# Routing twice in a mixture-of-experts block: gate weights stored inside the rows, one-hot tables of 16-bit numbers

## The chip, the cores and the metric

The kernel runs on one core of one Trainium2 chip. The metric is device time in microseconds (us), the median of several executions; the profile is one further execution of the same program.

## The reference

The input x has 64 sequences of 32 tokens with 256 channels (N = 2048 rows). Three blocks are added to it in turn: a cross attention to a context, a recurrent block whose mixture of experts routes each row to 2 of 8 small experts, and a second mixture of 8 larger experts in which each expert takes at most 512 rows. Only the second mixture is needed in detail:

```python
def _L0_ffn_ref(x, Wr, br, W1, b1, W2, b2):
    xf = x.reshape(N, C)                                  # layernorm is taken before
    topv, topi = jax.lax.top_k(xf @ Wr + br, K)           # K = 2 of E = 8
    gates = jax.nn.softmax(topv, axis=-1)
    cap = int(N * K / E * CAP_FACTOR)                     # 512
    sel = jax.nn.one_hot(topi, E, dtype=jnp.int32).sum(1)
    rank = jnp.cumsum(sel, axis=0) - sel
    keep = (sel > 0) & (rank < cap)
    ...
    buf = jnp.full((E, cap), N).at[eid, rank_c].set(tok, mode='drop')
    h = jax.nn.gelu(jnp.einsum('ecd,edh->ech', xpad[buf], W1) + b1, approximate=False)
    out = jnp.einsum('ech,ehd->ecd', h, W2) + b2          # times the gate, added to its row
```

## The kernel before, in words

Each stage is a block of its own: an instruction stream for each engine (TensorE, VectorE, ScalarE, GpSimd and SyncE, in the rows PE, DVE, ACT, POOL and SP), and the next block begins when every engine has come to the end of this one. Semaphores order the engines inside a block. SP issues most transfers, all into one queue; POOL issues the gathers and scatters of rows.

**A routing** (`route_phase`) is run twice, as `r1_` for the first mixture and as `r2_` for the second. A partition holds 16 rows (T), each with two copies (M2 = 32). DVE works out for each copy a slot in a list sorted by expert: the number of a tile of 128 slots (39 tiles at most in `r1_`, 32 in `r2_`) and the place in it. The list is inverted by a product: `in_tile` is the one-hot of the tile, `at_slot` that of the place, `values` holds `in_tile` twice, once multiplied on ACT by a number of the partition and once on DVE by the number of the copy, and PE sums 32 products of one `at_slot` (stationary) and one `values` (moving), eight for each of four `at_slot` instructions. From the sum, `inv`, DVE makes `source` and `target`, and POOL gathers rows by `source`. The one-hots are written as bf16, but compared from f32 tiles and f32 tables.

**The second router** (`second_router_phase`) loads the 2048 rows into `x2` with four transfers, measures them, turns them, makes logits, and finds the two largest. ACT also normalises all 16 tiles of rows here (`normalise_rows`, L1572), and SP writes them in four parts (`write_rows`, L1576) into `rows2`, whose rows have 258 numbers: 256 channels and two gate weights.

**The second routing** then has SP load the weights of experts 0 and 1 (two transfers of 1024 KB each). ACT issues one transfer that puts the two weights behind each row (L1801). POOL waits for the four parts of rows, for `source` and for that transfer before it gathers the 512 rows of expert 0. ACT splits the weights of expert 0 into a high part; a low part follows on DVE.

**The second experts** (`second_experts_phase`): PE turns the gathered rows, and from there on each expert is 48 and 96 products (L2558, L2574). When expert 0's rows are turned (`t_ready`), SP writes all of x into the output (L2512, 2048 KB) and loads expert 2. POOL gathers expert 1, makes the weights of expert 0, and waits for that write of the output (`out_written`); only then come, for each expert e, in this order: scatter of e-1, gather of e+2, the weights of e+1 (`choose_weights`), and the low parts of e+1 (`rest_w1` L2645 and `rest_w2` L2651). PE needs `rest_w1` of an expert before its first product.

**The first experts** (`first_experts_phase`) follow the first routing. ACT ends that routing with the high parts of the first weights (`first_high_parts`, up to the activation at L2824) and opens the next block with two more (L1940, L1944) before it can take the first gathered rows.

Of the kernel before, what the change touches and what calls it, by code (L numbers as in the profile page):

```python
# [7 lines left out]
I32 = mybir.dt.int32  # L8
U32 = mybir.dt.uint32
# [757 lines left out]

def constants():
# [12 lines left out]
            np.tile(P * np.arange(T) - (np.arange(T) == 0), (P, 1)), np.tile(np.arange(J1), (P, 1)), np.tile(p, (P, 1)),  # L781
            (P - p)[:, None], (2 * p)[:, None], np.tile(np.arange(2 * T), (P, 1))], axis=1).astype(np.float32),
# [448 lines left out]
def self_attention_phase(nc, w, rc, nT, sg, r_all, alpha, xb, stats, idle, ws, base, base_added, retired):  # L1231
# [4 lines left out]
    with ExitStack() as st:  # L1236
# [195 lines left out]
        def _(dve):  # L1432
# [70 lines left out]
         ("tiles", J1), ("low", P), ("p1", 1), ("p2", 1), ("copies", 2 * T))  # L1503
# [47 lines left out]
NG, GT = 4, T // 4  # L1551
NH, HT = 2, T // 2
# [17 lines left out]
def normalise_rows(act, xh, x, shift, rs, tiles, ready):  # L1570
    for t in tiles:
        act.activation(xh[:, t, :], x[:, t, :], ACT.Identity, bias=shift[:, t:t + 1], scale=rs[:, t:t + 1]).then_inc(ready, 1)  # L1572
# [163 lines left out]
def route_phase(nc, pre, rc, top, sel, sel_ready, weight, te, source, target, place_of, lg, capped, load, opening, early_work, scalar_work, gather,  # L1736
                rows=None, first=None):
# [7 lines left out]
    with ExitStack() as st:  # L1745
        p = Mem(nc, st)

        def sb(name, shape, dt=F32):
            return p.sb(pre + name, shape, dt)

        prefix, ones, reset, start, limit = [rc[n] for n in ("prefix", "ones", "reset", "first", "limit")]
        steps, tiles, lows, p1, copies = [rc[n] for n in ("steps", "tiles", "low", "p1", "copies")]
# [5 lines left out]
        slot, tile, place = sb("slot", [P, T, 2]), sb("tile", [P, M2]), sb("place", [P, M2])  # L1758
# [7 lines left out]
        inv = p.ps(pre + "inv", [P, 2, J])  # L1766
        step = p.sem(pre + "step")
# [9 lines left out]
        weight_ready = p.sem(pre + "weight_ready")  # L1777
        weight_written = p.sem(pre + "weight_written")
# [12 lines left out]

        @block.scalar
        def _(act):
# [4 lines left out]
            if capped:  # L1798
                act.activation(z[:], z[:], ACT.Exp).then_inc(exp_out, 1)
                act.wait_ge(weight_ready, 1)  # L1800
                act.dma_start(rows.rearrange("(p t) d -> p t d", p=P)[:, :, D:D + 2], weight[:]).then_inc(weight_written, 16)  # L1801
            else:
# [3 lines left out]
                early_work(act)  # L1806
            act.wait_ge(tile_ready, 1)
            act.activation(values[:, :, 0, :], in_tile[:], ACT.Copy, scale=p1[:, 0:1]).then_inc(v0_ready, 1)
# [3 lines left out]
        def _(pe):  # L1812
# [7 lines left out]
            for m in range(M2):  # L1820
                if m % (T // 2) == 0:
                    pe.wait_ge(at_ready, m // (T // 2) + 1)
                mm = pe.matmul(inv[:].rearrange("p a j -> p (a j)"), at_slot[:, m, :],
                               values[:, m].rearrange("p a j -> p (a j)"), start=(m == 0), stop=(m == M2 - 1))
# [3 lines left out]
        def _(dve):  # L1828
# [36 lines left out]
            for c in range(2):  # L1865
# [6 lines left out]
            dve.tensor_tensor(in_tile[:], tile[:].unsqueeze(2).to_broadcast([P, M2, J]),  # L1872
                              tiles[:, 0:J].unsqueeze(1).to_broadcast([P, M2, J]), ALU.is_equal).then_inc(tile_ready, 1)
            link(dve.scalar_tensor_tensor(out=place[:], in0=tile[:], scalar=-float(P), in1=flat, op0=ALU.mult, op1=ALU.add))
            dve.wait_ge(tile_ready, 1)
            dve.tensor_tensor(values[:, :, 1, :], in_tile[:], copies[:].unsqueeze(2).to_broadcast([P, M2, J]),
                              ALU.mult).then_inc(v1_ready, 1)
            for c in range(4):
                part = slice(T // 2 * c, T // 2 * c + T // 2)
                dve.tensor_tensor(at_slot[:, part], lows[:].unsqueeze(1).to_broadcast([P, T // 2, P]),  # L1880
                                  place[:, part].unsqueeze(2).to_broadcast([P, T // 2, P]), ALU.is_equal).then_inc(at_ready, 1)
# [338 lines left out]
def second_router_phase(nc, io, rc, eps, base, x2, rows, xa, xb, rows_written, top, sel, sel_ready):  # L2220
# [5 lines left out]
    with ExitStack() as st:  # L2226
# [3 lines left out]
        xh = xa[:].rearrange("p k (t d) -> p (k t) d", d=D)  # L2230
# [5 lines left out]
        rs = p.sb("cr_rs", [P, T])  # L2236
        tmp = p.sb("cr_tmp", [P, T])
        shift = p.sb("cr_shift", [P, T])
# [16 lines left out]
        xa_ready = p.sem("cr_xa_ready")  # L2255
# [8 lines left out]
        def _(sp):  # L2264
# [12 lines left out]
        def _(act):  # L2277
# [5 lines left out]
            def normalise(i):  # L2283
                normalise_rows(act, xh, x2, shift, rs, range(GT * i, GT * i + GT), xa_ready)
# [154 lines left out]
def second_experts_phase(nc, io, rc, rows, x2, source, target, first, b):  # L2439
# [15 lines left out]
    with ExitStack() as st:  # L2455
# [49 lines left out]
        def _(sp):  # L2505
# [5 lines left out]
            sp.wait_ge(t_ready, 2)  # L2511
            sp.dma_start(io["out"].rearrange("(t p) d -> p t d", p=P), x2[:]).then_inc(out_written, 16)  # L2512
# [229 lines left out]
def build_program(nc, io):  # L2742
    with ExitStack() as st:
# [13 lines left out]
        weight2 = m.sb("weight2", [P, T, 2])  # L2757
# [150 lines left out]
```

## Time and profile before

| | |
|---|---|
| median of 3 runs | 1207.54 us (1205.43 to 1208.26) |
| profiled execution | 1203.84 us, of which the span of the trace is 1202.1 us |
| busy, share of the span | PE 89%, PEld 81%, POOL 67%, DVE 64%, ACT 55% |
| mean granted clock of TensorE | 0.95 of full |
| the second experts, from PE's first product to the end | 1013.43 to 1202.1 us |

Busy shares are means over stages with different limits. PE is busy through most of the span, but in the two routings, near 735 and 990 us, it is nearly idle, and the time of those stages is that of a chain over DVE, ACT and the transfers.

### The profile page before, as it was taken

What the parts mean: (1) busy time and instruction counts of PE and PEld (TensorE: products, weight loads), DVE (VectorE), ACT (ScalarE), POOL (GpSimd) and SP (SyncE); (2) the same over time, 40 slices, a digit from 0 to 9 for tenths busy, and PEclk for the clock granted to TensorE, in tenths of its full rate; (3) what the DMA queues carried; (4) which work ended last, traced back from release to release, by engine and by line L of the source; (5) the groups of instructions that cost most, each with busy time, mean ns of one, the idle gap of its engine ahead of it and who ended that gap; (6) DMA issues with size and microseconds to landing.
All of it is one profiled execution on the core that took longest, in us unless ns stands there. A gap on an engine that the chain in (4) does not pass through costs nothing. (4 is left out here: it accounts for less than half of the span.)

```text
span 1202.1 us, 27579 instructions
## 1 busy us (share of the span) xinstructions
PE 1075.3 (89%) x8152; PEld 969.1 (81%) x8153; DVE 774.9 (64%) x2325; ACT 656.2 (55%) x1517; POOL 803.1 (67%) x841
## 2 busy tenths in 40 slices
PE   5999999999999999779799973899999834999998
PEld 3799999999999999668677752778888623899897
DVE  7566666666666666665456648966666566655664
ACT  2555655656556555153466757766666453554451
POOL 2687777777777778144678841787777503899895
PEclk9999999999999999889899986999999965999999
DMA  5211111121121111288000042133333257635610
GB/s 152 70 56 52 56 53 52 57 70 52 54 69 55 57 53 43 88 228 314 1 1 0 0 79 76 32 51 50 52 51 51 40 181 221 181 107 118 163 37 10
DMA packets 72147, 94.27 MB, mean 78 GB/s; under 512 B 14828, under 2 KB 52160, under 8 KB 72096
## 3 DMA queue, kind: packets, MB, share of 16 engines
q1 hardware_dynamic: 54000, 73.01, 18.9%
q0 software_dynamic: 16032, 20.62, 10.5%
q8 instruction: 26, 0.43, 0.1%
q10 hardware_dynamic: 2064, 0.02, 0.1%
q14 instruction: 25, 0.20, 0.1%
HBM read 73.69 MB, written 22.18 MB: 80 GB/s over the span
## 5 line engine op out<-in xcount | busy, mean ns | idle before, releaser
L1914 POOL DMA_INDIRECT e_x<-rows,source x71 | 75.1, 1057 | 95.9 <-DMA rows<-weight 37.4
L122 POOL TENSOR_TENSOR xa_qbd<-qs,xw_c_mask8s 128x512 fp32r<-128x512 f32 x128 | 131.5, 1048 | 6.1 <-POOLq L133 3.8
L511 PE MATMUL xa_ob<-xa_v,xa_pT 128*128 128x65 f32 x1024 | 133.4, 273 | 0.2 <-DVE xa_pT L702 0.2
L632 ACT ACTIVATE xa_kT<-xa_kvp,xw_bk 128x258 fp32r<-128x258 f32 x128 | 60.8, 476 | 129.1 <-PE xa_kvp L465 121.9
L649 ACT ACTIVATE xa_pr<-xa_pr,xa_nm 128x257 f32<-128x257 f32 x256 | 109.6, 499 | 35.2 <-DVE xa_nm L698 35.1
L511 PEld LDWEIGHTS xa_ob<-xa_v,xa_pT 128*128 128x128 f32 x1024 | 124.8, 192 | 0.3 <-DVE xa_pT L702 0.3
L691 DVE TENSOR_SCALAR_CACHE_REDUCE xa_pr<-xa_sc 128x257 f32<-128x257 f32 x256 | 98.1, 421 | 22.3 <-PE xa_sc L491 22.3
L594 POOL TENSOR_TENSOR xa_ol<-xa_om,xa_tl 128x256 f32<-128x256 f32 x64 | 47.1, 737 | 78.6 <-DVE xa_rinv L719 78.5
L1919 POOL DMA_INDIRECT base<-e_y,place x39 | 71.8, 1842 | 35.7 <-DVE e_y L2202 21.4
L2558 PE MATMUL e_hb<-e_xTs,e_w1s 128*128 128x512 f32 x384 | 92.0, 400 | 1.9 <-issue 1.9
L2612 ACT ACTIVATE e_h<-e_hb,rc_F_b 128x512 f32<-128x512 f32 x64 | 44.0, 688 | 89.3 <-PE e_hb L2558 89.3
L702 DVE TENSOR_SCALAR xa_pT<-xa_ptp 128x512 f32<-128x512 f32 x128 | 87.7, 685 | 6.5 <-PE xa_ptp L500 2.8
L2574 PE MATMUL e_yb<-e_w2s,e_hTs 128*128 128x256 f32 x768 | 89.1, 277 | 0.0
L2558 PEld LDWEIGHTS e_hb<-e_xTs,e_w1s 128*128 128x128 f32 x384 | 73.5, 193 | 18.1 <-issue 2.3
L2574 PEld LDWEIGHTS e_yb<-e_w2s,e_hTs 128*128 128x128 f32 x768 | 87.8, 188 | 0.1
L711 DVE TENSOR_TENSOR xa_total<-xa_ob,xa_plast 128x4 f32<-128x4 f32 x64 | 10.4, 162 | 119.0 <-PE xa_ob L511 119.0
L127 POOL TENSOR_TENSOR xa_cs<-xa_ctx,xa_cs 128x514 fp32r<-128x514 f32 x64 | 82.6, 1291 | 5.4 <-PE xa_sc L491 5.4
L1367 POOL TENSOR_TENSOR xs_oT<-sa_qkT,aw_c_mask 128x512 f32<-128x512 f32 x64 | 65.0, 1047 | 23.4 <-ACT sa_qkT L1410 23.4
L500 PE MATMUL xa_ptp<-xw_c_ident,xa_pr 128*128 128x128 f32 x512 | 76.8, 272 | 1.9 <-DVE xa_pT L702 1.9
L489 PE MATMUL xa_sc<-xa_kT,xa_qbd 128*128 128x258 f32 x256 | 77.8, 304 | 0.0
L491 PE MATMUL xa_sc<-xa_kT,xa_qbd 128*128 128x258 f32 x256 | 72.1, 282 | 0.0
L490 PE MATMUL xa_sc<-xa_kT,xa_qbd 128*128 128x258 f32 x256 | 72.1, 282 | 0.0
(371 smaller groups left out, 3284.7 us busy)
## 6 DMA issues: line engine op xcount, KB each, us to landing
e_w<-in_F_W SPq DMA_DIRECT2D x16, 1024.0 KB, 8.8
w<-in_W SPq DMA_DIRECT2D x24, 512.0 KB, 10.0
xa_ctx<-in_ctxT SPq DMA_DIRECT2D x32, 257.0 KB, 3.1
xa_ctx<-in_ctxT SPq DMA_DIRECT2D x64, 128.5 KB, 3.1
xa_vb<-vlx SPq DMA_DIRECT2D x64, 128.0 KB
rows<-xs_oT SPq DMA_DIRECT2D x8, 512.0 KB, 3.7
xs_oT<-in_x SPq DMA_DIRECT2D x4, 512.0 KB, 6.0
base<-xs_oT SPq DMA_DIRECT2D x4, 512.0 KB, 3.1
```

The source lines that it names most:

```text
L122: pool.tensor_tensor(dst, src, msk, ALU.mult).then_inc(o["q_ready"], 1)
L127: pool.tensor_tensor(o["cs"][:, par, 1, :, 0:S], o["ctx"][:, slot, :, par, :], o["cs"][:, par, 0, :, 0:S], ALU.subtract).then_inc(o["cr_re ...
L489: pe.matmul(out, qbd[:, par, 0, g, :], kT[:, par, 0, h, :], start=True, stop=False)
L490: pe.matmul(out, qbd[:, par, 0, g, :], kT[:, par, 1, h, :], start=False, stop=False)
L500: mm = pe.transpose(ptp[:, c:c + P], pr[:, par, g, P * t:P * t + P], ident[:])
L511: mm = pe.matmul(ob[:, 65 * g:65 * g + 65], pT[:, par, g, t, :], v[:, vs, t, g, :], start=(g == 0 and t == 0), stop=(g == G - 1 and t == 1 ...
L649: act.activation(pr[:, par, g, :], pr[:, par, g, :], ACT.Exp, bias=nm[:, par, g:g + 1], scale=-1.0).then_inc(exp_ready, 1)
L691: dve.tensor_scalar(pr[:, par, g, :], sc[:, g, 0:S], CLAMP, None, ALU.min, ALU.min, accum_out=mx[:, par, g:g + 1]).then_inc(clip_ready, 1)
L702: dve.tensor_scalar(pT[:, par, 2 * h:2 * h + 2].rearrange("p g t c -> p (g t c)"), ptp[:], 1.0, None, ALU.min).then_inc(pT_ready, 1)
L1914: return pool.indirect_dma_start(out=out, out_offset=None, in_=rows, in_offset=bass.IndirectOffsetOnAxis(ap=index, axis=0))
L2558: mm = pe.matmul(hb[:, f % HB, :], w1s[:, a, k, P * f:P * f + P], xTs[:, b, k, :], start=(n == 0), stop=(n == 5))
L2574: mm = pe.matmul(yb[:, s % 2, 0:D], hTs[:, a, f, P * s:P * s + P], w2s[:, par, b, f, :], start=(f == 0 and (a, b) == (0, 0)), stop=(f == M ...
```

## The change

Four things are changed.

1. **One-hots.** A new input `c_hot` (2304 numbers of 16 bits for each partition) holds the tables that are compared, already repeated. Each routing loads it as the first transfer of SP's block. `tile` and `place` become bf16, so all operands of `in_tile`, the second `values` and `at_slot` have 16 bits, and the copies become the innermost dimension. PE then reads `at_slot` with a step of 8 numbers (16 bytes) and `values` with a step of 32 (64 bytes).
2. **Gate weights with the rows.** The second router's normalised rows lie in SBUF with 258 numbers each (`xh2`). DVE writes the weights straight into them, and rows and weights go out together in four transfers of 516 KB. The transfer L1801 and POOL's wait for it are gone.
3. **Half of the normalising moves.** ACT normalises 8 tiles in the second router and 8 in the second routing, after its exponential. All four writes of rows move into the second routing, into SP's queue behind the load of expert 0.
4. **Expert 1's weights** are loaded in the second experts' block, when expert 0's rows are turned, ahead of the write of the output.

```diff
+        "c_hot": halves(np.concatenate([np.repeat(np.arange(P), HG), np.repeat(np.arange(J1), 2 * T), np.arange(2 * T)])),
...
-        in_tile = sb("in_tile", [P, M2, J], BF16)
-        at_slot = sb("at_slot", [P, M2, P], BF16)
-        values = sb("values", [P, M2, 2, J], BF16)
+        in_tile = sb("in_tile", [P, J, M2], BF16)
+        at_slot = sb("at_slot", [P, M2 // HG, P, HG], BF16)
+        values = sb("values", [P, 2, J, M2], BF16)
...
         @block.sync
         def _(sp):
+            sp.dma_start(hot[:], hot_table).then_inc(hot_loaded, 16)
             load(sp)
...
             pool.wait_ge(source_ready, 1)
-            if capped:
-                pool.wait_ge(weight_written, 16)
             gather(pool)
...
                 act.activation(z[:], z[:], ACT.Exp).then_inc(exp_out, 1)
-                act.wait_ge(weight_ready, 1)
-                act.dma_start(rows.rearrange("(p t) d -> p t d", p=P)[:, :, D:D + 2], weight[:]).then_inc(weight_written, 16)
...
-                early_work(act)
+            early_work(act)
...
-                mm = pe.matmul(inv[:].rearrange("p a j -> p (a j)"), at_slot[:, m, :],
-                               values[:, m].rearrange("p a j -> p (a j)"), start=(m == 0), stop=(m == M2 - 1))
+                mm = pe.matmul(inv[:].rearrange("p a j -> p (a j)"), at_slot[:, m // HG, :, m % HG],
+                               values[:, :, :, m].rearrange("p a j -> p (a j)"), start=(m == 0), stop=(m == M2 - 1))
...
+            dve.wait_ge(hot_loaded, 16)
+            dve.tensor_tensor(in_tile[:], tiles_of, tile[:].unsqueeze(1).to_broadcast([P, J, M2]), ALU.is_equal).then_inc(tile_ready, 1)
...
+            for c in range(M2 // HG):
+                dve.tensor_tensor(at_slot[:, c], lows, place[:, HG * c:HG * c + HG].unsqueeze(1).to_broadcast([P, P, HG]),
+                                  ALU.is_equal).then_inc(at_ready, 1)
...
-            for i in range(NG):
-                sp.wait_ge(xa_ready, GT * i + GT)
-                write_rows(sp, rows, xh, i, rows_written)
...
-            act.wait_ge(shift_ready, 1)
-            normalise(0)
             root(1)
             store_logits(2)
             store_logits(3)
+            act.wait_ge(shift_ready, 1)
+            normalise(0)
             normalise(1)
-            act.wait_ge(shift_ready, 2)
-            normalise(2)
-            normalise(3)
             act.activation(spare[:], eps[:], ACT.Exp)
...
             sp.wait_ge(t_ready, 2)
+            load_second_experts(sp, io, w, w_loaded, 1, 1)
             sp.dma_start(io["out"].rearrange("(t p) d -> p t d", p=P), x2[:]).then_inc(out_written, 16)
...
+        def write_second_rows(sp):
+
+            load_second_experts(sp, io, e2["w"], e2["w_loaded"], 0, 0)
+            sp.wait_ge(weight2_ready, 1)
+            for i in range(NG):
+                sp.wait_ge(xh2_ready, GT * i + GT)
+                sp.dma_start(rows2.rearrange("(p t) d -> p t d", p=P)[:, GT * i:GT * i + GT, :],
+                             xh2[:, GT * i:GT * i + GT, :]).then_inc(rows2_written, 16)
```

## Rows read from the trace of the kernel before

**Rows 1.** Chain that ended last: start, us, what.

```profile
1013.43 13.94 PE e_hb L2558 x48
```

**Rows 2.** Timeline, second router's end: start, us, engine, line, operation [idle before <-releaser].

```profile
978.56 6.00 ACT L1572 ACTIVATE xs_oT<-xs_oT,cr_shift,cr_rs 128x256 f32<-128x256 f32 x12
...
983.59 0.29 DVE L1543 TENSOR_TENSOR sel<-sel 128x128 f32<-128x128 f32 x1
...
985.87 0.20 ACT L2314 ACTIVATE cr_spare<-eps 128x1 f32<-128x1 f32 x1
986.38 0.37 SPq L2411 DMA_DIRECT2D e_w<-in_F_W  x1
```

**Rows 3.** Timeline, second routing.

```profile
987.67 0.66 ACTq L1801 DMA_DIRECT2D rows<-weight  x1
...
991.23 1.23 DVE L1872 TENSOR_TENSOR r_in_tile<-r_tile,rc_route 128x1024 bf16<-128x1024 f32 x1
...
999.51 0.18 DVE L1891 TENSOR_SCALAR source<-target 128x32 int32<-128x32 int32 x1
...
1002.13 1.03 POOL L1914 DMA_INDIRECT e_x<-rows,source  x1 [37.42 <-DMA rows<-weight]
```

**Rows 4.** DMA issues, windows of one issue each: size, us to landing.

```profile
xs_oT<-base SPq DMA_DIRECT2D x1, 512.0 KB, 4.1
...
rows<-weight ACTq DMA_DIRECT2D x1, 16.0 KB, 13.7
...
rows<-xs_oT SPq DMA_DIRECT2D x1, 512.0 KB, 2.6
...
out_x<-xs_oT SPq DMA_DIRECT2D x1, 2048.0 KB, 11.2
```

**Rows 5.** Windows, stretches of heavy transfers: busy us, clock, DMA share, GB/s.

```profile
992.50:999.70 7.20, 2.41 (x32) 1.80 (x32) 6.39 (x9) 5.24 (x6) 0.00 (x0) 0.50 1.10 367
...
1013.00:1018.00 5.00, 4.57 (x11) 3.65 (x12) 1.21 (x3) 0.69 (x1) 1.51 (x4) 0.50 1.06 345
```

**Rows 6.** Timeline, first routing and the start of the first experts.

```profile
734.35 1.46 DVE L1872 TENSOR_TENSOR r_in_tile<-r_tile,rc_route 128x1248 bf16<-128x1248 f32 x1
...
735.85 1.38 ACT L1808 ACTIVATE r_values<-r_in_tile,rc_route 128x1248 bf16<-128x1248 bf16 x1
...
737.33 4.62 DVE L1880 TENSOR_TENSOR r_at_slot<-rc_route,r_place 128x1024 bf16<-128x1024 f32 x4
...
742.01 0.70 PE L1823 MATMUL r_inv<-r_values,r_at_slot 128*128 128x78 bf16 x8 [0.43 <-DVE r_at_slot L1880]
...
743.26 0.20 ACT L2824 ACTIVATE alpha<-r_all 128x1 f32<-128x1 f32 x1
...
744.71 0.39 DVE L1910 TENSOR_SCALAR place<-place 128x39 int32<-128x39 int32 x1
...
745.69 1.06 ACT L1940 ACTIVATE e_w1h<-w 128x1024 fp32r<-128x1024 f32 x1 [2.23 <-PEq L1745]
```

**Rows 7.** Timeline, second experts: POOL's wait and low parts, PE's second and seventh expert.

```profile
1022.93 0.98 POOL L1914 DMA_INDIRECT e_x<-rows,source  x1 [8.25 <-DMA out_x<-xs_oT]
...
1030.71 4.79 POOL L2645 TENSOR_TENSOR e_w1s<-e_w,e_w1s 128x1024 fp32r<-128x1024 f32 x2 [1.38 <-ACT e_w1s L2588]
...
1038.97 11.15 PE L2558 MATMUL e_hb<-e_xTs,e_w1s 128*128 128x512 f32 x48
...
1147.15 4.75 POOL L2645 TENSOR_TENSOR e_w1s<-e_w,e_w1s 128x1024 fp32r<-128x1024 f32 x2
...
1152.79 11.16 PE L2558 MATMUL e_hb<-e_xTs,e_w1s 128*128 128x512 f32 x48
```

**Rows 8.** Groups by line and shape, 925 to 1030 us: count, busy us, mean ns.

```profile
L2716 DVE TENSOR_TENSOR e_hTs<-e_h,e_hTs 128x512 fp32r<-128x512 f32 x8 | 5.5, 693 | 0.3
...
L1876 DVE TENSOR_TENSOR r_values<-r_in_tile,rc_route 128x1024 bf16<-128x1024 bf16 x1 | 1.2, 1225 | 0.0
...
L1866 DVE TENSOR_TENSOR r_v<-sel,r_rank 128x128 f32<-128x128 f32 x2 | 0.7, 374 | 0.1
```

More of the change, by code:

```diff
@@ L765, in _, with halves @@
             dve.wait_ge(mean_stored, 1)
+def halves(v):
+    return np.tile((v.astype(np.float32).view(np.uint32) >> 16).astype(np.uint16), (P, 1))
 def constants():
@@ L1502 @@
 ROUTE = (("prefix", P), ("ones", P), ("reset", P), ("iota", E), ("first", E), ("limit", E), ("steps", T),
-         ("tiles", J1), ("low", P), ("p1", 1), ("p2", 1), ("copies", 2 * T))
+         ("tiles", J1), ("p1", 1), ("p2", 1))
 def routing_constants(io, m):
@@ L1551 @@
 NG, GT = 4, T // 4
+HG = T // 2
 NH, HT = 2, T // 2
@@ L1571, in normalise_rows @@
     for t in tiles:
-        act.activation(xh[:, t, :], x[:, t, :], ACT.Identity, bias=shift[:, t:t + 1], scale=rs[:, t:t + 1]).then_inc(ready, 1)
+        act.activation(xh[:, t, 0:D], x[:, t, :], ACT.Identity, bias=shift[:, t:t + 1], scale=rs[:, t:t + 1]).then_inc(ready, 1)
 def write_rows(sp, rows, xh, i, written):
@@ L1733, in _, with route_phase @@
             mark_two(dve, link, ix, ixf, iota, sel, sel_ready)
-def route_phase(nc, pre, rc, top, sel, sel_ready, weight, te, source, target, place_of, lg, capped, load, opening, early_work, scalar_work, gather,
-                rows=None, first=None):
+def route_phase(nc, hot_table, pre, rc, top, sel, sel_ready, weight, te, source, target, place_of, lg, capped, load, opening, early_work, scalar_work, gather,
+                weight_ready=None, first=None):
     J, M2 = J2 if capped else J1, 2 * T
@@ L1751, in route_phase @@
         prefix, ones, reset, start, limit = [rc[n] for n in ("prefix", "ones", "reset", "first", "limit")]
-        steps, tiles, lows, p1, copies = [rc[n] for n in ("steps", "tiles", "low", "p1", "copies")]
+        steps, tiles, p1 = [rc[n] for n in ("steps", "tiles", "p1")]
         z, t1 = sb("z", [P, T]), sb("t1", [P, T])
@@ L1805, in _ @@
                 act.activation(weight[:, :, 1], z[:], ACT.Exp).then_inc(exp_out, 1)
-                early_work(act)
+            early_work(act)
             act.wait_ge(tile_ready, 1)
-            act.activation(values[:, :, 0, :], in_tile[:], ACT.Copy, scale=p1[:, 0:1]).then_inc(v0_ready, 1)
+            act.activation(values[:, 0], in_tile[:], ACT.Copy, scale=p1[:, 0:1]).then_inc(v0_ready, 1)
             scalar_work(act)
@@ L1871, in _ @@
             link(dve.tensor_copy(tile[:], tile_i[:]))
-            dve.tensor_tensor(in_tile[:], tile[:].unsqueeze(2).to_broadcast([P, M2, J]),
-                              tiles[:, 0:J].unsqueeze(1).to_broadcast([P, M2, J]), ALU.is_equal).then_inc(tile_ready, 1)
+            dve.wait_ge(hot_loaded, 16)
+            dve.tensor_tensor(in_tile[:], tiles_of, tile[:].unsqueeze(1).to_broadcast([P, J, M2]), ALU.is_equal).then_inc(tile_ready, 1)
             link(dve.scalar_tensor_tensor(out=place[:], in0=tile[:], scalar=-float(P), in1=flat, op0=ALU.mult, op1=ALU.add))
             dve.wait_ge(tile_ready, 1)
[L1876 to L1881, printed above, removed]
+            dve.tensor_tensor(values[:, 1], in_tile[:], copies.unsqueeze(1).to_broadcast([P, J, M2]), ALU.mult).then_inc(v1_ready, 1)
+            for c in range(M2 // HG):
+                dve.tensor_tensor(at_slot[:, c], lows, place[:, HG * c:HG * c + HG].unsqueeze(1).to_broadcast([P, P, HG]),
+                                  ALU.is_equal).then_inc(at_ready, 1)
             if not capped:
@@ L2283, in normalise @@
             def normalise(i):
-                normalise_rows(act, xh, x2, shift, rs, range(GT * i, GT * i + GT), xa_ready)
+                normalise_rows(act, xh, x2, shift, rs, range(GT * i, GT * i + GT), xh_ready)
             def store_turned(i):
```

44 lines of the change are left out of this document (23 added, 21 removed).

## Prediction

> **What bounds the kernel now.** I read the chain that ended last first. From the first product of the second experts at 1013.43 us to the end it is PE, expert after expert [rows 1]. So whatever brings that product forward shortens the kernel by as much, as long as nothing then holds PE up. I went back from there along the timeline.
>
> In the second routing, POOL's first gather starts at 1002.13 although `source` is ready at 999.51 + 0.18 = 999.69. The row names what it waited for: the transfer of gate weights, issued at 987.67 and landed 13.7 later, at 1001.37 [rows 3, 4]. It is 16 KB, but it ends with the 4 MB of expert weights beside it. The first limit of this stage is thus the drain of the transfers and the second, 1.7 us behind, the chain over DVE.
>
> One block earlier, DVE is done at 983.59 + 0.29 = 983.88, ACT at 985.87 + 0.20 = 986.07, and the next block's first work is at 986.38 [rows 2]. ACT, with its 16 normalisations, ends that block.
>
> In the first routing DVE ends at 744.71 + 0.39 = 745.10 and ACT at 743.26 + 0.20 = 743.46, and the next block begins at 745.69 [rows 6]. DVE ends it, with 1.64 us over ACT.
>
> The last place is the second experts. POOL waits for the write of the output until 1022.93. It then gathers and waits 1.38 us for ACT, and from 1030.71 on it works through: the low parts of expert 1 start there, those of expert 6 at 1147.15, five experts on, 23.3 us each [rows 7]. PE's period in the same stretch is (1152.79 - 1038.97) / 5 = 22.8 [rows 7]. POOL is the slower one and eats up its lead: expert 6's low part is done at 1147.15 + 4.75 = 1151.90, only 0.89 before PE starts on it [rows 7]. That PE never waits for it now is luck of 0.89 us.
>
> **The first routing: -1.75 us.** Six DVE instructions per routing get operands of 16 bits alone. No row shows such an instruction. One with two 16-bit tiles and an f32 table takes 1225 ns for 1024 elements, and f32 takes 693 ns for 512 [rows 8], so the bounds are 1.22 us (no gain) and 0.69 us (two elements where there was one). I take 0.69, since operand size is all that tells the new form from the old one. By the Trainium skill ("VectorE: DVE Perf Modes", the perf-mode tier table) `tensor_tensor` in bf16 runs at twice its f32 rate, which would be the same 0.69; no run here shows it yet.
>
> From `in_tile` at 734.35 to the end of the four `at_slot` at 737.33 + 4.62 = 741.95 it is 7.6 us now [rows 6]; with halves it is about 4.1, which puts the end at 738.5. PE comes later than that: it also needs the `values` from ACT, which is busy until 735.85 and ends them at 735.85 + 1.38 = 737.23 as before [rows 6]. Four groups of eight at 0.70 end at 740.0. Now DVE ends 745.10 - 742.71 = 2.4 after PE, so it would end at 742.4. ACT's work is unchanged, and its 743.46 then sets the block's end. The next block opened 0.31 after the last engine in one case and 0.59 in the other [rows 2, 6], so at 743.8 to 744.05 in place of 745.69: a gain of 1.65 to 1.9. ACT opens that block with two instructions of 1.06 [rows 6] before it can take the gathered rows, so all of it is kept. If the 16-bit form gains nothing, this is 0.
>
> PE reads with steps of 16 and 64 bytes. The nearest row is DVE with one f32 operand at a step of 64 bytes: 374 ns [rows 8] where 128 elements otherwise take 290 [rows 2], 1.28 times as long. With that, PE's four groups take 3.6 and DVE ends at 743.2, still under ACT's 743.46. The bound above (more than 1.28) is a rival below.
>
> The new table is 0.59 MB. It is issued as the block begins. A load of 512 KB on an idle queue landed after 4.1 us [rows 4]; `in_tile` is 4.85 us into the second routing [rows 2, 3] and further into the first, where ACT's 8 normalisations and the ranks lie ahead. So it costs nothing there; in the second it is late by a few tenths at worst, and DVE has slack.
>
> **The second routing: -2.1 us.** Twelve normalisations took 6.00 [rows 2]; moving 8 takes 4.0 from ACT in the router, which then ends near 982; DVE's 983.88 ends the block, and the next one opens 2.19 earlier, at 984.19. DVE's chain moves with it, and `source` comes at 997.5 at the latest. ACT's other 8 normalisations take 4.0 after its exponential and end about when `in_tile`, which moves to 991.23 - 2.19 = 989.04 [rows 3], starts; the `values` on ACT wait for nothing more.
>
> The gather now waits for rows. In SP's queue lie, in order, the table (0.59 MB), expert 0 (2.10) and the rows (2.11): 4.80 MB, at the 367 GB/s at which expert weights ran [rows 5], 13.1 us. Around the bytes, a 512 KB load takes 4.1 - 1.4 = 2.7 us more and a 512 KB write 2.6 - 1.4 = 1.2 [rows 4]; this begins with a load and ends with a write, so I take 2.0. Rows land at 984.19 + 13.1 + 2.0 = 999.3. The gather followed 0.76 after the landing before [rows 3, 4]: 1000.05 against 1002.13. At 1.2 around the bytes the gain is 2.9; at 2.7 and 345 GB/s [rows 5] it is 0.6. What leaves the path is the slow little transfer; what comes on it is 2.11 MB of rows, in place of the 2.10 MB of expert 1.
>
> **The second experts: +3.4 us.** Those 2.10 MB are not gone. They go out ahead of the write of the output, on the same queue, and take 2.10 / 0.367 = 5.7 us. POOL's wait ends that much later relative to the rest. The 1.38 us that it then waited for ACT absorb a part, so its low parts are late by 4.3. As POOL has no idle time from there to expert 6, PE finds expert 6's low part 4.3 - 0.89 = 3.4 late, and all of that stays to the end. ACT itself needs expert 1's weights only after expert 0's first products, which end at 1013.43 + 13.94 = 1027.37 [rows 1], and by then they have landed. Bounds: 345 GB/s gives 3.8. Below, the output's 11.2 us [rows 4] are 4.3 more than its 5.7 + 1.2; if that vanishes behind the longer queue, the delay falls to 1.4 and costs nothing.
>
> **Sum.** -1.75 - 2.1 + 3.4 = -0.45. The profiled execution took 1203.84 us (span 1202.1, 1.7 around it), so 1203.4; against the median of 1207.54, 3.7 higher than that execution, 1207.1. A change under 0.2% (2.4 us) can't be told from none here.
>
> **Rivals.**
>
> *The output's write is covered* (chance 0.20). Its landing moves by less than 2.3 us, POOL keeps its lead, and both gains stay: -3.85, 1203.7. For it: the 4.3 us unexplained in its landing. Against: one queue, the bytes ahead of it are real. It counts as faster from a delay under 3.7.
>
> *Rows are written at the output's pace* (0.17, slower). The output is the only long write in the trace, 2048 KB in 11.2 us on an idle queue [rows 4]. If the 2.11 MB of rows need the same 10 us behind expert 0, which lands at 984.19 + 7.3 + 2.7 = 994.2, the gather starts near 1005.0, 2.8 later than before, and the sum is -1.75 + 2.8 + 3.4 = +4.45: 1212.0. Against: 512 KB pieces took 2.6. It decides from rows of about 8 us.
>
> *The 16-bit compare is no faster* (0.08): the first gain is 0, the second stays as rows set it; +1.3, 1208.8.
>
> *PE pays for its steps* (0.05, slower). If its groups take k times as long, DVE ends the first routing at 737.25 + 2.8k + 2.4: no gain from k = 1.95, slower in all from 2.4. At k = 3 the first routing loses 2.95, while the second's products still end no later than its rows; the sum is +4.25, 1211.8. The Trainium skill ("SBUF — State Buffer", the section "Door 1") has a rule for it: SBUF lines are 16 bytes, and each access that goes on to a new line pays; both of PE's operands would pay at every number. DVE's 374 ns agree that it costs something, not that it doubles.
>
> **How the numbers follow.** The forecast has 0.50: no measurable change, 1207.1, by itself between 1204.5 and 1210. Cases of both signs hold the rest, so the range goes from 1203.3, which takes in the covered write, to 1210.9, short of the full price of slow rows. Faster: 0.20 and 0.05 from the forecast's own lower bounds, 0.25. Slower: 0.17 + 0.05 and 0.01 from its upper ones, 0.23. The same: 0.52.
>
> **What would show it.** Right: `at_slot` near 0.69 us; the second router's block ended by DVE near 983.9 less the first gain; POOL's first gather released by the transfer of rows, about 3.85 earlier than 1002.13 in the span; POOL's wait for the output ending 5.7 later relative to PE's first product; PE stopping for `rest_w1` at the starts of experts 1 to 6 by about 3.4 in all. Wrong: no such stops (the first rival), a gather later than 1002 less the first gain (the second), `at_slot` at 1.22 (the third), or products of eight well over 0.9 (the fourth).

## Result and the profile after: slower by 0.36%

The changed kernel takes 1211.24 us (median of 20 runs, 1206.85 to 1216.45); the kernel before, timed beside it, 1206.92 (20 runs, 1203.39 to 1210.54). The ratio is 1.0036, 95% interval 1.0023 to 1.0049, that is 2.8 to 5.9 us more. The forecast was no measurable change, 1207.1.

The span of its profile is 1208.5 us. Each kernel was profiled a second time later (`before_again`, `after_again` below). The stages are bounded by single rows: DVE's first instruction of the first routing, ACT's first one in the first experts (L1940 before, L1947 after), POOL's first one in the second router, its first gather in the second routing, PE's first e_hb product, the end.

| stage, us | before, its second profile | after, its second profile | mean difference | predicted |
|---|---|---|---|---|
| first routing | 16.48, 16.47 | 15.28, 15.30 | -1.19 | -1.75 |
| first experts | 218.87, 219.95 | 222.02, 221.81 | +2.51 | 0 |
| second router to first gather | 37.57, 38.66 | 36.74, 35.86 | -1.82 | -2.1 |
| gather to first product | 11.30, 11.37 | 11.43, 11.41 | +0.08 | 0 |
| first product to the end | 188.67, 188.15 | 193.66, 193.86 | +5.35 | +3.4 |

The sum is +4.9, against the 4.3 that the runs show. What lies ahead of the first routing is the same code in every kernel here and took from 726 to 733 us in their profiles. That is more than the change moves, and is why stages are compared.

The first routing, answering to [rows 6], from the timeline (start, us, engine, line, operation [idle before <-releaser]):

```profile
736.18 2.49 DVE L1887 TENSOR_TENSOR r_at_slot<-r_hot,r_place 128x1024 bf16<-128x1024 bf16 x4
...
737.34 4.59 PE L1832 MATMUL r_inv<-r_values,r_at_slot 128*128 128x78 bf16 x32 [6.57 <-ACT r_values L1817]
...
742.04 0.20 DVE L1895 TENSOR_SCALAR r_copy<-r_inv 128x39 f32<-128x39 f32 x1 [2.29 <-PE r_inv L1832]
...
743.68 0.39 DVE L1917 TENSOR_SCALAR place<-place 128x39 int32<-128x39 int32 x1
...
744.65 1.06 ACT L1947 ACTIVATE e_w1h<-w 128x1024 fp32r<-128x1024 f32 x1 [1.10 <-PEq L1754]
```

The four `at_slot` take 2.49 in place of 4.62, 0.62 each in a row (the second `values` of the second routing, alone, 0.69, further down). PE then has all its operands and works without a pause, 4.59 us for 32 products, 143 ns each, where eight took 0.70 (88 ns each): its steps make a product 1.6 times as long. DVE waits 2.29 for PE, still ends the block, and the next one opens at 744.65 in place of 745.69. As the routing itself opened 0.16 later (729.37 against 729.21), its gain is 1.20.

Some 18 us later that gain is gone. Timeline and windows of the first experts (windows: busy us of PE, PEld, DVE, ACT, POOL with counts, then the granted clock, DMA share, GB/s):

```profile
760.04 2.88 PE L2113 MATMUL e_yb<-e_w2s,e_hTs 128*128 128x256 f32 x12 [2.38 <-issue]
```

```profile
757.00:760.00 3.00, 0.66 (x3) 0.19 (x1) 3.00 (x5) 2.97 (x7) 2.63 (x2) 1.00 0.10 22
760.00:763.00 3.00, 2.96 (x13) 2.99 (x14) 2.05 (x4) 1.72 (x2) 0.29 (x1) 0.51 0.07 22
763.00:766.00 3.00, 3.00 (x16) 2.49 (x16) 2.71 (x3) 0.90 (x3) 1.98 (x2) 0.92 0.04 3
```

PE idles 2.38 us before the first e_yb (the products that make an expert's output), and in the next window its clock is at half (0.51, 1.2 GHz), so the twelve products take 2.88 us. The same products and windows of the kernel before:

```profile
760.73 1.68 PE L2106 MATMUL e_yb<-e_w2s,e_hTs 128*128 128x256 f32 x12 [2.05 <-issue]
```

```profile
757.00:760.00 3.00, 1.68 (x9) 1.07 (x7) 3.00 (x4) 2.97 (x7) 2.70 (x2) 1.00 0.02 0
760.00:763.00 3.00, 2.27 (x16) 2.17 (x17) 3.00 (x6) 2.76 (x3) 1.81 (x2) 1.00 0.15 44
```

There the clock stays at 1.00, and the products take 1.68 after 2.05 of idle time. From the opening of the first experts to the end of this first e_yb it is 16.72 before and 18.27 after: 1.55 lost, more than the 1.20 gained.

The clock had also risen at another place of the work. Windows of 1 us, first of the kernel before, then of the one after:

```profile
752.00:753.00 1.00, 1.00 (x5) 0.80 (x4) 1.00 (x2) 0.81 (x1) 0.00 (x0) 0.51 0.11 16
753.00:754.00 1.00, 1.00 (x5) 0.82 (x5) 1.00 (x2) 0.94 (x3) 0.37 (x1) 1.00 0.00 0
```

```profile
752.00:753.00 1.00, 1.00 (x3) 0.76 (x3) 1.00 (x2) 0.96 (x3) 0.36 (x1) 0.50 0.00 0
753.00:754.00 1.00, 1.00 (x5) 0.51 (x3) 0.61 (x2) 0.94 (x3) 1.00 (x1) 0.88 0.00 0
```

It rises near 753.0 before and 753.2 after. From the opening of the first routing that is 23.8 and 23.9, the same; from the opening of the first experts, which came earlier, it is 7.3 and 8.6.

The second router's end and the second routing, answering to [rows 2, 3], from the timeline:

```profile
985.06 0.20 ACT L2311 ACTIVATE cr_spare<-eps 128x1 f32<-128x1 f32 x1
...
985.79 0.29 DVE L1550 TENSOR_TENSOR sel<-sel 128x128 f32<-128x128 f32 x1
...
986.43 0.33 SPq L1795 DMA_DIRECT2D r_hot<-in_c_hot  x1
...
992.11 0.69 DVE L1885 TENSOR_TENSOR r_values<-r_in_tile,r_hot 128x1024 bf16<-128x1024 bf16 x1
...
997.88 0.18 DVE L1898 TENSOR_SCALAR source<-target 128x32 int32<-128x32 int32 x1
...
1003.41 1.03 POOL L1921 DMA_INDIRECT e_x<-rows,source  x1 [36.59 <-ACTq L1754]
```

DVE ends the router now. `source` is ready 11.6 after the block opens (13.3 before), but the gather starts at 17.0. It follows the rows. The DMA issues, in windows of one issue each (size, us to landing), answering to [rows 4], are the last part of rows, issued at 990.9, and the output:

```profile
rows<-xs_oT SPq DMA_DIRECT2D x1, 516.0 KB, 11.7
...
out_x<-xs_oT SPq DMA_DIRECT2D x1, 2048.0 KB, 16.7
```

The rows land at 990.9 + 11.7 = 1002.6, 16.2 after the opening (15.4 in after's second profile), and the gather comes 0.8 later. The output lands 16.7 after its issue, 11.2 before. What that does to POOL and PE, timeline answering to [rows 7], the chain, and PE's group from 1030 us on (busy, mean ns, idle before it and its releaser):

```profile
1030.82 0.99 POOL L1921 DMA_INDIRECT e_x<-rows,source  x1 [14.84 <-DMA out_x<-xs_oT]
...
1036.17 4.74 POOL L2643 TENSOR_TENSOR e_w1s<-e_w,e_w1s 128x1024 fp32r<-128x1024 f32 x2
...
1154.14 4.75 POOL L2643 TENSOR_TENSOR e_w1s<-e_w,e_w1s 128x1024 fp32r<-128x1024 f32 x2
```

```profile
1014.84 13.39 PE e_hb L2556 x48
...
1061.99 2.39 POOL e_w1s L2643
1064.38 0.26 issue
1064.64 11.27 PE e_hb L2556 x48
...
1182.15 10.99 PE e_hb L2556 x48
1193.13 10.92 PE e_yb L2572 x96
```

```profile
L2556 PE MATMUL e_hb<-e_xTs,e_w1s 128*128 128x512 f32 x336 | 78.7, 393 | 4.0 <-POOL e_w1s L2643 4.0
```

POOL now stands in the chain at every expert from 1 to 6. Its wait for the output ends 15.98 after the first product (9.50 before), its first low part starts 21.33 after it (17.28), and from there it needs 23.6 us for an expert. PE stops for it six times, 4.0 us in all.

### The profile page after: what moved, and what is told of

Read it like the earlier page. It is cut to its first block and busy times, and to the rows that moved or that the text cites. A ratio compares the mean times of both kernels' runs of the same rounds, so it can differ in the third digit from the quotient of the medians.

```text
span 1208.5 us, 27583 instructions
## 1 busy us (share of the span) xinstructions
PE 1083.5 (90%) x8152; PEld 976.2 (81%) x8153; DVE 773.6 (64%) x2325; ACT 657.5 (54%) x1517; POOL 803.4 (66%) x841
## 3 DMA queue, kind: packets, MB, share of 16 engines
q0 software_dynamic: 16032, 20.62, 10.7%
## 6 DMA issues: line engine op xcount, KB each, us to landing
rows<-xs_oT SPq DMA_DIRECT2D x4, 516.0 KB, 11.6
```

## The experiments

Names with a_ are made from the kernel after, with b_ from the one before. The ratios are against the kernel before, run beside them on the same chip, in five rounds. The stages are those of the table above.

| kernel | first routing | first e_yb | first experts | router to gather | to product | to the end | ratio, 95% interval |
|---|---|---|---|---|---|---|---|
| a_out_first | 15.31 | 2.69 | 222.97 | 36.05 | 11.37 | 188.16 | 0.9988 (0.9968 to 1.0008) |
| a_e1_behind_rows | 15.29 | 2.90 | 221.90 | 37.11 | 11.36 | 187.97 | 0.9994 (0.9976 to 1.0012) |
| b_e1_late | 16.46 | 1.66 | 220.63 | 35.73 | 10.01 | 194.17 | 1.0003 (0.9986 to 1.0019) |
| b_half_ahead | 16.49 | 1.66 | 220.67 | 36.06 | 9.99 | 190.56 | 0.9993 (0.9977 to 1.0009) |
| b_out_first | 16.57 | 1.66 | 221.24 | 35.73 | 9.82 | 189.48 | 0.9965 (0.9944 to 0.9986) |
| b_onehots | 15.28 | 2.89 | 221.59 | 38.90 | 11.36 | 187.94 | 1.0010 (0.9993 to 1.0027) |
| a_copies_outer | 16.46 | 1.67 | 220.11 | 35.07 | 11.37 | 188.55 | 0.9966 (0.9943 to 0.9989) |
| a_warm | 15.29 | 2.04 | 221.60 | 37.39 | 11.41 | 188.83 | 0.9993 (0.9976 to 1.0010) |
| a_fill | 15.27 | 1.66 | 220.75 | 37.01 | 11.43 | 188.73 | 0.9995 (0.9979 to 1.0012) |
| b_onehots_out_first | 15.29 | 2.89 | 221.66 | 35.21 | 10.78 | 187.66 | 0.9980 (0.9963 to 0.9997) |
| best | 15.28 | 1.67 | 221.26 | 35.58 | 10.82 | 188.53 | 0.9983 (0.9966 to 1.0000) |

### Where expert 1's weights are loaded

**a_out_first.** 

```diff
-            load_second_experts(sp, io, w, w_loaded, 1, 1)
             sp.dma_start(io["out"].rearrange("(t p) d -> p t d", p=P), x2[:]).then_inc(out_written, 16)
+            load_second_experts(sp, io, w, w_loaded, 1, 1)
```

> The kernel after, with the write of the output put ahead of the load of expert 1 in the second experts' block (the two lines change places). Theory Q, the queue: the loss is made in the second experts, where 2.10 MB ahead of the output hold POOL up. POOL's wait for the output then ends 9 to 10.5 us after PE's first product (before 9.50, after 15.98), PE does not stop for the low parts at the starts of experts 1 to 6, from the first product to the end it is 188.7 to 190 (before 188.7, after 193.7), and the median falls from 1211 to about 1206. Rival F, the first experts: the loss is made between 745 and 962, where the 1.0 us won became 2.1 lost; the tail may get shorter, but the time stays near 1210, and the second router opens near 966.5 again. Rival L: expert 1's weights now land too late themselves (after the output, near 1030), ACT splits them late, POOL waits for ACT, and half of the stall stays: 1208.5.

Theory Q held: from the first product to the end it is 188.16, and the interval of the ratio lies below after's. Timeline of POOL:

```profile
1028.03 1.45 POOL L1921 DMA_INDIRECT e_x<-rows,source  x1 [9.50 <-DMA out_x<-xs_oT]
...
1034.18 2.42 POOL L2643 TENSOR_TENSOR e_w1s<-e_w,e_w1s 128x1024 fp32r<-128x1024 f32 x1
```

With the product at 1017.34, the wait ends 10.7 after it and the low part starts 16.84 after it. F is right that the first experts are long again (222.97), but not that the time stays.

**a_e1_behind_rows.**

```diff
                              xh2[:, GT * i:GT * i + GT, :]).then_inc(rows2_written, 16)
+            load_second_experts(sp, io, e2["w"], e2["w_loaded"], 1, 1)
...
-            load_second_experts(sp, io, w, w_loaded, 1, 1)
```

> The kernel after, with expert 1's load moved back into the second routing, as the last transfer of SP's queue behind the rows. Theory Q: the rows land as after (16 us into the routing), the output's write is issued with nothing ahead, POOL's wait ends 9 to 10.5 us after the first product, no stall of PE, and the median is about 1206. Rival C, contention: the load runs from 1002.5 to 1008.5 beside the gathers of expert 0; if they pay for it, the first product comes 13 or more after the first gather (after 11.43), and the median is 1207.5 or more. Rival F: near 1210, since the loss lies in the first experts.

No stall either (187.97), and no contention: the product comes 11.36 after the gather, so rival C fell as a mechanism. The median, 1208.33, is 2 above the 1206 of theory Q and inside the range that rival C gave. Beside a before of 1207.96 its ratio can't be told from a_out_first's.

**b_e1_late.**

```diff
-                    lambda sp: [load_second_experts(sp, io, e2["w"], e2["w_loaded"], e, e) for e in range(2)],
+                    lambda sp: load_second_experts(sp, io, e2["w"], e2["w_loaded"], 0, 0),
...
+            load_second_experts(sp, io, w, w_loaded, 1, 1)
             sp.dma_start(io["out"].rearrange("(t p) d -> p t d", p=P), x2[:]).then_inc(out_written, 16)
```

> The kernel before with one part of the change alone: expert 1's load taken out of the second routing and put into the second experts ahead of the output's write. Theory Q: the transfer of gate weights lands with expert 0's weights, about 5 us earlier than at 1001.37, so the gather follows source, near 1000.3, 1.8 earlier than 1002.13; the tail from the first product to the end grows from 188.7 to 193 or 194; together 1209 to 1210.5. Rival H: the write of the output is hidden, the tail stays at 188.7, and the median falls to about 1205.

The tail grows to 194.17 by this edit alone, so rival H fell. The gain in the second routing is larger than I took it: the gather follows `source`, and the product comes 10.0 after the gather, not 11.3.

**b_half_ahead.** As b_e1_late, with expert 1's two transfers on either side of the output's write.

> b_e1_late with half the dose: of expert 1's weights only the first transfer (1.05 MB) lies ahead of the write of the output, the second behind it. By the reckoning of theory Q POOL's wait ends 2.9 us later relative to the first product (1.05 MB at 367 GB/s), the 1.38 that it then waited for ACT absorb a part, so its first low part is 1.5 late, and the 0.89 of slack at expert 6 leave 0.6 at the end: the tail is 189 to 190 (188.7 with nothing ahead, 194.2 with all of it). A rival without thresholds, where every byte ahead counts alike: half of 5.5, the tail is 191.4.

190.56 lies between the two forecasts. Measured against b_out_first (below), in which the product comes equally early, half the bytes make POOL's wait end 2.2 later, the first low part 0.7, the end 1.1; all of them (b_e1_late) 5.7, 4.2 and 4.7. Half the dose costs a quarter: the cost does not grow evenly with the bytes. Over six profiles one relation fits, the start of POOL's first low part after PE's first product against the tail:

| a_out_first | before | b_out_first | b_half_ahead | after | b_e1_late |
|---|---|---|---|---|---|
| 16.84, 188.16 | 17.28, 188.67 | 17.72, 189.48 | 18.41, 190.56 | 21.33, 193.66 | 21.88, 194.17 |

At 17.5 us and less the tail is 188 to 189; above, each us of delay costs about 1.1. The other nine profiles agree: in eight the low part starts at 15.9 to 17.5 and the tail is 187.7 to 188.8, and in after's second one they are 21.6 and 193.9.

**b_out_first.** As b_e1_late, with the load behind the write.

> The kernel before with expert 1's load alone moved: out of the second routing, and in the second experts behind the write of the output. Nothing of the one-hots or of the rows is changed. Theory Q: the tail from first product to end is 188 to 189 as before, and the second routing keeps what it won with the load ahead of the output, the gather released by source 13.6 us after the block opens (before 15.75) and the first product 10 to 11.4 later; 1203.5 to 1205, about 2 to 4 less than before. Rival L: expert 1's weights land too late, the tail is 191 or more and the time that of before or above.

```profile
999.44 0.18 DVE L1891 TENSOR_SCALAR source<-target 128x32 int32<-128x32 int32 x1
...
999.90 1.03 POOL L1914 DMA_INDIRECT e_x<-rows,source  x1 [35.58 <-DVE source L1891]
...
1027.44 4.78 POOL L2646 TENSOR_TENSOR e_w1s<-e_w,e_w1s 128x1024 fp32r<-128x1024 f32 x2 [1.37 <-ACT e_w1s L2589]
```

One load moved, and nothing else of the change, makes a kernel that beats both: 0.9965, 1202.64, below the 1203.5 to 1205 expected. Without the 2.10 MB beside it the 16 KB transfer lands 9.4 after its issue in place of 13.7, before `source`. POOL waits 1.37 for ACT as before, so the late load is hidden. The tail is 0.8 longer than before's: the product comes 1.5 earlier after the gather, and PE now stops for POOL twice, 0.6 each, ahead of experts 5 and 6. That is the small slack which the prediction found.

### What the one-hots gain and lose

**b_onehots.** The hunks of the one-hots alone, from the diff ahead of the prediction, put on the kernel before.

> The kernel before with the 16-bit one-hots alone, in both routings. Theory Q: the first routing wins 1.0 to 1.2 us and keeps about half of it; the second routing loses up to 1.6, since the 0.59 MB table lies ahead of 4.2 MB of weights with which the 16 KB transfer ends; 1206.5 to 1208. Rival F: the shorter first routing brings the first experts out of step each time, with a product at half clock near 760 and more scatters of 2.3 us in place of 1.6, and the second router opens 2 later than before: 1209.5 to 1211.

The first routing wins 1.2, the first e_yb takes 2.89, and the gather is released by the 16 KB transfer again, 16.66 after the opening (15.75 and 16.06 in the two profiles of before), with the table's 0.59 MB ahead of it. Both expected losses are there. The median, 1208.52, lies between the two forecasts, and the interval of its ratio reaches into both.

**a_copies_outer.** a_out_first with a compact table and the old layout:

```diff
-        in_tile = sb("in_tile", [P, J, M2], BF16)
-        at_slot = sb("at_slot", [P, M2 // HG, P, HG], BF16)
-        values = sb("values", [P, 2, J, M2], BF16)
+        in_tile = sb("in_tile", [P, M2, J], BF16)
+        at_slot = sb("at_slot", [P, M2, P], BF16)
+        values = sb("values", [P, M2, 2, J], BF16)
...
-                dve.tensor_tensor(at_slot[:, c], lows, place[:, HG * c:HG * c + HG].unsqueeze(1).to_broadcast([P, P, HG]),
+                dve.tensor_tensor(at_slot[:, HG * c:HG * c + HG], lows.unsqueeze(1).to_broadcast([P, HG, P]),
+                                  place[:, HG * c:HG * c + HG].unsqueeze(2).to_broadcast([P, HG, P]),
```

> a_out_first with the one-hots still of 16-bit numbers alone but in the old layout, copies outermost: the compared number is read with step 0 in the innermost dimension, and PE reads both operands without steps. Two questions. Is the 0.69 us of DVE bound to the layout? Theory: operand size alone decides, 0.69 again; rival: an innermost step of 0 undoes it, 1.1 to 1.25. And what do PE's steps cost? Groups of eight products at 0.70 (first routing) in place of 1.15, so that PE ends 1.5 to 1.9 earlier where DVE is as fast. For the clock: if the late rise of PE's clock in the first experts comes from the time at which the routing's products end, it stays (rise 4.3 us or more after the first e_ab product, the first e_yb at 2.9); if it comes from their being spread by the steps, it goes (rise 3.3 after, e_yb at 1.67). Median 1205 to 1208.

```profile
740.45 4.63 DVE L1888 TENSOR_TENSOR r_at_slot<-r_hot,r_place 128x1024 bf16<-128x1024 bf16 x4
...
743.99 0.70 PE L1833 MATMUL r_inv<-r_values,r_at_slot 128*128 128x78 bf16 x8 [0.43 <-DVE r_at_slot L1888]
```

My theory fell and the rival held: 16-bit operands with an innermost step of 0 take 1.16 each, as f32 did. PE's groups are back at 0.70, so the steps are what cost it 1.6 times. And the clock is well again: e_yb 1.67, 16.71 from the opening to its end. That does not decide between the two reasons in the expectation, since with the slow compare the routing is as long as before. The kernel is at 0.9966, 1203.24, below the 1205 to 1208 expected, although its one-hots gain nothing; its table is small, and its gather comes 1.0 earlier than a_out_first's.

**a_warm.**

```diff
             mm.then_inc(inv_ready, 1)
+            if not capped:
+                for _ in range(4):
+                    pe.matmul(pb[:, 0, :], at_slot[:, 0].rearrange("p j m -> p (j m)")[:, 0:P],
+                              at_slot[:, 0].rearrange("p j m -> p (j m)")[:, 0:512], start=True, stop=True)
...
+            def fill(n):
+                for _ in range(n):
+                    pe.matmul(hb[:, 0, :], ident[:], ident[:], start=True, stop=True)
+
+            fill(3)
             turn_x(0, 0)
+            fill(4)
             tiles(pe, step, 1)
```

> a_out_first with products on PE that nobody reads: four of 512 columns behind the inverting products of the first routing, three ahead of the first turned rows of the first experts and four behind them. They fill PE's idle time from about 742 to 748.6. Theory K, the clock: what the first routing wins is lost because PE's clock rises 4.3 to 4.6 us after the first e_ab product (before 3.3), the first e_yb is 0.35 late, PE idles 2.4 in place of 2.04 and the clock falls back for 3 us (e_yb 2.9 in place of 1.67). With PE kept busy the clock is up before the first e_ab product or soon after, e_yb takes 1.67, and from the first experts' opening to its end it is 16.7 or less (18.25 in the kernels with the new one-hots): 1.5 us less than a_out_first in the profile. Rival: the late e_yb is a matter of DVE's order, not of the clock; then 18.2 stays.

Half right. The clock rises 5.6 after the opening (8.6 in after, 7.3 in before), and the first e_yb ends at 16.78, nearly as expected. But the clock falls all the same near 763.0, in the middle of it, and stays at half until 766.4; e_yb takes 2.04, not 1.67, and the first experts take 221.60. This one settles no more than that the time of the rise hangs on what PE did before.

**a_fill.**

```diff
+                if static(j) and j == 1:
+                    for _ in range(8):
+                        pe.matmul(yb[:, 0:P], ident[:], ident[:], start=True, stop=True)
                 if there(j, 1):
                     pe.wait_ge(hh_ready, j)
```

> a_out_first with eight products of 128 columns on PE, into the bank of the first e_yb and read by nobody, in the 2.0 to 2.4 us that PE waits before it. Theory K: the clock falls back after that idle stretch; with the products in it the clock stays at full, the first e_yb takes 1.67, and from the opening of the first experts to its end it is 17.0 to 17.3 (18.25 in a_out_first, 16.7 in the kernels with the old one-hots), since the 0.35 by which e_yb starts late stays. Rival: the clock falls at that place whatever PE does; 2.7 to 2.9 and 18.2 again.

Windows of a_fill, across the place that holds the idle stretch elsewhere:

```profile
752.00:754.00 2.00, 2.00 (x14) 1.70 (x13) 2.00 (x3) 2.00 (x4) 1.30 (x2) 1.00 0.01 0
754.00:757.00 3.00, 2.16 (x19) 1.96 (x17) 3.00 (x4) 2.97 (x6) 2.69 (x2) 1.00 0.10 25
757.00:760.00 3.00, 3.00 (x20) 2.69 (x21) 2.89 (x5) 1.39 (x2) 0.60 (x2) 1.00 0.06 19
```

The clock stays at 1.00, the real e_yb takes 1.66, and it ends 17.23 after the opening, 1.0 earlier than in a_out_first, as theory K had it. The first experts take 220.75 in place of 222.97. The gain of the whole stage is less sure than that of e_yb: between b_onehots_out_first and best, which in this stage differ by the same filling, it is 0.4. In the median 1 us does not show: 0.9995 beside 0.9988, each uncertain by 0.2%.

**b_onehots_out_first** is b_onehots with expert 1's load behind the output, as in b_out_first.

> The kernel before with two parts: the 16-bit one-hots in both routings, and expert 1's load behind the write of the output. Rows and gate weights go as before. Theory Q: tail 188 to 189; the second routing's gather is released by source or by the 16 KB transfer some 11.5 to 13 us after the block opens (before 15.75); the first routing's gain is used up by the clock (theory K); 1202.5 to 1204.5, the best so far. Rival: the 16 KB transfer ends with the last bytes of table and weights, the gather stays near 15, and the time is that of b_out_first or 1 above.

The stages came as expected (gather released by `source`, 12.89 after the opening, tail 187.66), the median did not: 1206.19 against 1202.5 to 1204.5, and no better than b_out_first's 1202.64. `in_tile` waits 0.9 for the table, so the gather gains 0.7 on b_out_first's 13.58, and the product comes 1.0 later after it; the first routing's gain goes to the clock. But the five stages of this profile sum to 2.2 less than b_out_first's, and the intervals of the two ratios overlap: which of the two is faster is not shown.

**best.** b_onehots_out_first with the eight products of a_fill, `fill(2)` ahead of each turned tile of the second experts and three products behind the last.

> b_onehots_out_first (one-hots of 16 bits, expert 1's load behind the output, rows and gate weights as before) with unread products on PE where its clock matters: eight ahead of the first e_yb, two ahead of each of the four turned tiles that open the second experts, three behind the last. From b_onehots_out_first: first routing 15.3, first e_yb ends 17.0 to 17.3 after the opening in place of 18.25 (1.1 gained), and the first 48 products of the second experts take 11.2 to 12 in place of 13.4 if the clock has risen by then (1.4 to 2.2 gained); 1200 to 1202.5, ratio 0.994 to 0.996. Rival: the clock is not up at the first product, or PE's gain there is waited away for DVE and ACT; then no faster than b_out_first, 1202.6.

The first 48 products take 11.23 at full clock (13.4 in after), and the tail stays at 188.53. The lines of PE between 1030 and 1195 us name the cause: idle before e_hb, in us, and its releaser.

```profile
L2579 PE MATMUL e_hb<-e_xTs,e_w1s 128*128 128x512 f32 x336 | 78.5, 393 | 1.7 <-POOL e_w1s L2668 1.7
```

A PE that comes earlier waits for POOL: the rival's case. The ratio, 0.9983, is short of the 0.994 to 0.996 expected. The lowest ratios are those of b_out_first and a_copies_outer; they can't be told apart, and their intervals overlap this one's.

### The first experts again

**before_again, after_again.** Both kernels unchanged, one profiled execution each.

> The kernel before, unchanged, for a second profile. If its first experts (from their opening to the second router's) take 220 to 221.5, as in the four kernels made from it, then the 218.87 of the first profile was a short one, and 1.3 to 2.5 of the 3.15 us by which after's were longer there are chance. If they take 219 again, the scatters of the changed kernel are slower for a reason. First e_yb at 1.67 in either case.

> The kernel after, unchanged, for a second profile. Theory K: first routing 15.3, the first e_yb at 2.7 to 2.9 us and its end 18.2 to 18.3 after the opening of the first experts; these take 221.6 to 223 in all. From the first product to the end 193.5 to 194.2. Second routing's gather 16.4 to 17.5 after the block's opening.

Before's second profile lies between the cases, 219.95; after's is 221.81. Together with the others: with the old one-hots or a_copies_outer's, six profiles of the first experts at 218.87 to 221.24, mean 220.25, first e_yb 1.66 to 1.68 each time; with the new layout and nothing filled in, six at 221.59 to 222.97, mean 221.99, first e_yb 2.69 to 2.90 each time. The change costs 1.7 there, and with 1.7 in place of 2.51 the stages sum to +4.2. The rest of the 3.15 in the first pair of profiles belongs to that execution of before: 7 of POOL's 39 scatters there took over 2 us, 9 to 13 in every other profile, whatever its one-hots.

## Why the prediction was wrong

**First routing, -1.75: the wrong engine, and the end of it missed.** The 16-bit price was right, 0.69 for an instruction alone. The Trainium skill ("VectorE: DVE Perf Modes", the perf-mode tier table) has bf16 `tensor_tensor` at twice its f32 rate, and the 0.69 agree. The step "operand size is all that tells the new form from the old one" was wrong, as a_copies_outer shows: the layout carries it. The Trainium skill has that condition, on the same page in "What auto-detection actually checks": 16 bits and a step of one for every tensor; the 1.16 of a_copies_outer agree. PE's steps were taken at 1.28 from DVE's row and cost 1.64. The formula of the fourth rival, DVE ends at 737.25 + 2.8k + 2.4, gives 744.2 with that, and 744.07 was measured; so PE's steps belonged into the sum, which was 0.6 too good without them. By the Trainium skill ("SBUF — State Buffer", "Door 1") an access that goes on to a new 16-byte line pays, and the 143 ns beside 88 agree.

**"All of it is kept": the step that failed.** I followed the gain to ACT's first two instructions and stopped. In all six profiles with the new layout and nothing filled in, PE's clock rises 8.5 to 9.0 after the opening in place of 7.3 to 7.8, the first e_yb starts 15.3 to 15.6 after it in place of 15.0 to 15.1, PE idles 2.3 to 2.6 in place of 2.05, and the clock falls. That turned -1.2 into about +0.5. a_fill shows the last link.

The rise does not come later by itself. Counted from the opening of the first routing it lies at 23.8 to 24.3 in fourteen of the fifteen profiles, with either layout. The shorter routing brought the first experts forward and left the rise where it was, so that they ran longer at half clock. Only in a_warm, with more work on PE behind the routing, does it lie at 20.9, and there the first e_yb starts at 14.7. Why the rise keeps its place is open; no kernel here has the short routing without PE's steps, which would part the two.

**Second routing, -2.1: right in kind, its size partly by luck.** The router shortened by 2.1 and 3.0 in the two pairs (2.19 forecast), the rows landed 16.2 and 15.4 after the opening (15.1 forecast, 16.6 the upper bound), the means give -1.8. More gained in the router and more lost on the rows nearly cancel. The 2.6 us of [rows 4] for a write of 512 KB are from the first router; in the second router of the kernel before, the same writes took 4.2 to 5.1, and these nearer rows would have put the landing at 15.9 to 16.8. What I missed is the alternative: b_out_first gets 2 to 3 us from the same stage by taking expert 1's bytes away, and leaving the rows where the router hid them.

**Second experts, +3.4: right in kind, 2 too small.** The wait moved by 5.7 between b_out_first and b_e1_late, as worked out, and 1.5 of it was absorbed. Two terms were missing. A stopped PE pays twice: six blocks of 48 products take 11.26 after a stop in place of 10.99, 1.6 in all. (The 11.15 of [rows 7] is such a block of 10.99 with the 0.16 in which its first product overlaps the one before.) And POOL, once it is the bound, takes 23.6 an expert, not 23.3. Stops of 4.0 and these 1.6, less 0.55 by which the first block was shorter, are the 5.0 of the first pair.

**Sum.** Of the 4.8 between forecast and median difference (-0.45 against +4.3), the first routing and its echo make about 2.3, the tail 2, and the second routing 0.3. The rival with slow rows gave 1212.0, the right time by a mechanism that isn't there: its gather was to come at 20.8 after the opening, not at 17.0. The covered write fell with b_e1_late.

## What to carry to other kernels

A gain has to be followed past the next engine's first instruction, to the first place where the waiting engine's clock or lead can change; here a stage that was 1.2 us shorter gave back 1.7. Bytes on one queue are moved, not removed: ask who waits for what lies behind them, and put a load last whose reader is late anyway. An engine whose lead over the next one has shrunk to 0.9 us after 120 us is nearly the bound already, even if nobody waits for it yet.

## What the runs showed of the hardware

- `tensor_tensor` on 16-bit operands of 1024 elements, several in a row: 0.62 us with unit steps innermost, 1.16 with a step of 0 in one of them.
- PE with bf16 operands at steps of 16 and 64 bytes: 143 ns a product of 78 columns, 88 without steps, both at half clock.
- PE's clock fell after idle stretches of 2.3 to 2.6 us in six profiles and not after 2.05 to 2.06 in six others, at the same place of the program; in a_warm, where it had risen earlier, it fell after 2.0. So the length of the stretch alone does not decide.
- A gather on POOL takes 0.95 to 1.03 us, but the third and the fourth of the second experts' first four take 1.97 to 1.99 (before, after). In b_out_first these two take 0.95, although DVE's low parts run beside them there too, and it is the fifth that takes 1.96; its product comes 1.5 earlier after the first gather. What makes a gather slow is not shown.
